# Cross-attention on eight cores: eleven input loads in place of fourteen, and new orders of work for all engines

### What is the reference?

```python
# layer 0: x (4, 1024, 256), ctx (4, 154, 256), weights 256 x 256
q, k, v = left @ Wq, right @ Wk, right @ Wv
attn = softmax(q @ k.T * 256 ** -0.5)
y = attn @ v + left
# layer 1: Q = y, K = V = ctx, H = 16, D_K = 64, weights 256 x 1024
scores = Qh @ Kh.T / sqrt(64) + triu(NEG_INF, k=1)
ctx = softmax(scores) @ Vh
z = y + ctx.reshape(B, Lq, 1024) @ W_O
out = (z - mean(z)) * rsqrt(var(z) + 1e-5) * gamma + beta
```

### What was edited?

Three pairs of loads are joined: `x0` and `x1` become one load `x`, the first layer's value weights `wv0` come in one load with the first half of the key weights `wk0h`, and `mask` comes with the first half of the query weights `wq0h` (the mask came after the value weights before). To be adjacent in SBUF, `wv0` moves from the space of `blocks` to that of `pt`, so the first move into that part of `pt` also waits for the first layer's values. All five orders and the bank lists are new. The operations that change engine:

| from | to | operations |
|---|---|---|
| ScalarE | VectorE | keys_out 0, queries_out 3, values_out 0 and 1, values_tail_out, wq_hi 3, turned_out 15, tail_out 3 |
| ScalarE | GpSimd | wq_hi 0, wo_hi 3 |
| VectorE | GpSimd | ctx_lo, wq_lo 1 and 2, wv_lo 0 and 1, wo_lo 0 |
| VectorE | ScalarE | wq_hi 1, queries_out 2 |
| GpSimd | VectorE | y_lo 0, wq_hi 2, wv_lo 3 |
| GpSimd | ScalarE | wv_hi 2, wo_hi 0 |

```diff
@@ -37,71 +37,69 @@
 TOGETHER = ((0,), (1,), (2, 3))
 SUMS = ((0, 1), (2,), (3,))
 
-PACKED = (("first", KD * D + KD * JZ), ("wq0", KD * D), ("x0", KD * N // 2), ("x1", KD * N // 2), ("wv0", KD * D),
-          ("wk0h", KD * HALF), ("wq0h", KD * HALF), ("wk1h", KD * HALF), ("wv0h", KD * HALF), ("wv1h", KD * HALF),
-          ("mask", J), ("wq1h", KD * HALF), ("wo0h", PAIRS // 2 * D), ("wo1h", PAIRS // 2 * D))
+PACKED = (("first", KD * D + KD * JZ), ("wq0", KD * D), ("x", KD * N), ("wv0_wk0h", KD * D + KD * HALF),
+          ("wq0h_mask", KD * HALF + J), ("wk1h", KD * HALF), ("wv0h", KD * HALF), ("wv1h", KD * HALF),
+          ("wq1h", KD * HALF), ("wo0h", PAIRS // 2 * D), ("wo1h", PAIRS // 2 * D))
 
 ORDERS = {
     "tensor": """
-        warm, keys0 0, keys0 1, mix 0, mix 1, scores0 0, scores0 1, scores0 2, scores0 3, values0_main,
-        values0_tail, turn0 0, turn0 1, turn0 2, turn0 3, keys 0, keys 1, y 0, y 1, keys 2, queries 0,
-        queries 1, scores 0, scores 1, queries 2, scores 2, queries 3, scores 3, scores 4, keys 3, scores 5,
-        queries 4, queries 5, scores 6, scores 7, scores 8, queries 6, scores 9, values_tail, queries 7,
...
+        warm, keys0 0, keys0 1, mix 0, mix 1, scores0 2, scores0 1, scores0 0, scores0 3, values0_main,
+        values0_tail, turn0 0, turn0 1, turn0 2, turn0 3, keys 1, y 0, y 1, keys 0, queries 0, queries 1,
+        scores 0, scores 1, scores 2, queries 3, queries 2, scores 3, scores 4, scores 5, queries 4, keys 3,
+        keys 2, scores 6, queries 5, scores 7, scores 8, scores 9, values_tail, queries 7, queries 6, scores 10,
...
     "scalar": """
-        keys0_out 1, mix_out 0, mix_out 1, exp0 0, exp0 1, exp0 2, exp0 3, values0_main_hi, values0_tail_hi,
-        turn0_main_hi, turn0_tail_hi, keys_out 0, turn0_tail_again, wq_hi 0, y_hi 0, y_hi 1, wv_hi 0, wv_hi 1,
-        keys_out 2, queries_out 1, keys_out 1, wo_hi 1, wv_hi 3, wq_hi 3, exp 0 0, exp 0 1, exp 1 0, exp 1 1,
-        queries_out 3, exp 2 0, exp 2 1, exp 3 0, exp 3 1, exp 4 0, exp 4 1, queries_out 4, keys_out 3,
...
+        keys0_out 1, mix_out 0, mix_out 1, exp0 2, exp0 0, exp0 1, exp0 3, values0_main_hi, values0_tail_hi,
+        wq_hi 1, turn0_main_hi, turn0_tail_hi, turn0_tail_again, wv_hi 1, wv_hi 0, y_hi 0, y_hi 1, wv_hi 3,
+        keys_out 1, queries_out 1, wo_hi 1, wv_hi 2, exp 0 1, exp 0 0, exp 1 1, exp 1 0, queries_out 2, exp 2 0,
+        exp 2 1, exp 3 0, exp 3 1, exp 4 0, exp 4 1, exp 5 0, keys_out 3, keys_out 2, queries_out 4, exp 5 1,
...
     "vector": """
-        ctx_lo, keys0_out 0, max0 0, max0 1, max0 2, max0 3, inverse0 0, inverse0 1, norm0 0, inverse0 2,
-        inverse0 3, norm0 3, norm0 1, norm0 2, values0_main_lo, turn0_main_lo, turn0_tail_lo, values0_tail_lo,
-        wq_hi 1, y_add 0, y_add 1, wq_lo 1, y_lo 1, wv_lo 0, queries_out 0, wv_lo 1, wv_lo 2, wq_lo 2,
-        masked 0 0, max 0 0, masked 0 1, max 0 1, max 1 0, max 1 1, inverse 0, max 2 1, max 2 0, queries_out 2,
...
+        keys0_out 0, max0 2, max0 1, max0 0, inverse0 2, max0 3, inverse0 0, norm0 2, inverse0 1, norm0 0,
+        inverse0 3, norm0 1, values0_main_lo, norm0 3, values0_tail_lo, turn0_main_lo, turn0_tail_lo, y_add 0,
+        y_add 1, y_lo 0, y_lo 1, keys_out 0, wv_lo 3, wq_hi 2, queries_out 0, wq_hi 3, masked 0 1, max 0 1,
+        masked 0 0, max 0 0, max 1 0, max 1 1, inverse 0, max 2 0, max 2 1, queries_out 3, inverse 1, shuffle 0,
...
     "gpsimd": """
-        ctx_hi, wq_lo 0, y_lo 0, wv_hi 2, wq_hi 2, wq_lo 3, wo_hi 0, norm 0, wv_lo 3, norm 1, norm 2, norm 3,
-        norm 4, push 0 1, norm 5, norm 6, norm 7, norm 8, push 1 2, norm 9, norm 10, norm 11, norm 12, norm 13,
-        push 2 3, norm 14, norm 15""",
+        wq_hi 0, ctx_hi, wq_lo 1, ctx_lo, wq_lo 0, wq_lo 2, wv_lo 1, wv_lo 0, wo_hi 3, norm 0, wq_lo 3, norm 1,
+        norm 2, norm 3, norm 4, push 0 1, norm 5, norm 6, norm 7, norm 8, push 1 0, norm 9, norm 10, norm 11,
+        norm 12, wo_lo 0, push 2 1, norm 13, norm 14, norm 15""",
     "sync": """
-        push 0 0, push 0 2, push 0 3, push 1 1, push 1 3, push 1 0, push 2 1, push 2 2, store 2, store 1,
-        store 0, store 3""",
+        push 0 3, push 0 0, push 0 2, push 1 1, push 1 3, push 1 2, push 2 2, push 2 0, store 1, store 0,
+        store 3, store 2""",
 }
...
@@ -180,7 +178,7 @@
 def readers_before(g):
 
     if g == 0:
-        return tuple(("keys", other) for other in range(G))
+        return (("values0_main",), ("values0_tail",), *(("keys", other) for other in range(G)))
     if g == 1:
         return (*(("wv_lo", c) for c in range(4)), ("values_tail",))
     return (("attend", g - 2, len(RANGES[g - 2]) - 1),)
@@ -206,17 +204,18 @@
         def from_early(at, k, n):
             return early[:, at:at + k * n].rearrange("p (k n) -> p k n", k=k)
 
-        wq0_s, wv0_s = (from_early(n * KD * D, KD, D) for n in range(2))
-        keys0, mix = (from_early(KD * (2 * D + n * J), KD, J) for n in range(2))
-        probs0 = from_early(KD * (2 * D + 2 * J), NT, JZ)
+        wq0_s = from_early(0, KD, D)
+        keys0, mix = (from_early(KD * (D + n * J), KD, J) for n in range(2))
+        probs0 = from_early(KD * (D + 2 * J), NT, JZ)
 
         first = sb("first", [P, KD * (D + JZ)])
         wk0_s = first[:, 0:KD * D].rearrange("p (k n) -> p k n", k=KD)
         ctx = first[:, KD * D:].rearrange("p (k n) -> p k n", k=KD)
         x_cols = sb("x_cols", [P, 2, KD, N // 2])
-        wq_raw = sb("wq_raw", [P, 2, KD, HALF])
+        wq_mask = sb("wq_mask", [P, 2 * KD * HALF + J])
+        wq_raw = [wq_mask[:, at:at + KD * HALF].rearrange("p (k n) -> p k n", k=KD) for at in (0, KD * HALF + J)]
+        mask = wq_mask[:, KD * HALF:KD * HALF + J]
         wo_raw = sb("wo_raw", [P, PAIRS, D])
-        mask = sb("mask", [P, J])
         gamma_b = sb("gamma_b", [P, D])
         beta_b = sb("beta_b", [P, D])
 
@@ -238,8 +237,10 @@
 
         pt = sb("pt", [P, 2, BLOCKS, NT, HG + 1, TR])
 
-        wk_s, wv_s = (pt[:, n].rearrange("p b t h n -> p (b t h n)")[:, 0:KD * H * DK]
-                      .rearrange("p (f k n) -> p f k n", f=2, k=KD) for n in range(2))
+        under = [pt[:, n].rearrange("p b t h n -> p (b t h n)") for n in range(2)]
+        wv0_s = under[0][:, 0:KD * D].rearrange("p (k n) -> p k n", k=KD)
+        wk_s, wv_s = (u[:, at:at + KD * H * DK].rearrange("p (f k n) -> p f k n", f=2, k=KD)
+                      for u, at in zip(under, (KD * D, 0)))
         cT = split("cT", [P, PAIRS, N])
 
         centred = x_cols[:, :, :, :].rearrange("p f k n -> p (f k n)").rearrange("p (t d) -> p t d", t=NT)
@@ -271,6 +272,8 @@
 
 
         loaded = {name: sem(name + "_in") for name, _ in PACKED}
+        loaded.update({name: loaded[whole] for name, whole in (("wv0", "wv0_wk0h"), ("wk0h", "wv0_wk0h"),
+                                                               ("wq0h", "wq0h_mask"), ("mask", "wq0h_mask"))})
         affine_in = sem("affine_in")
         out_done = sem("out_done")
         moved = [sem(f"moved{n}") for n in range(len(MOVES))]
@@ -336,9 +339,10 @@
         @block.sync
         def _(sp):
             at = 0
-            into = {"first": first[:, :], "wq0": wq0_s, "x0": x_cols[:, 0], "x1": x_cols[:, 1], "wv0": wv0_s,
-                    "wk0h": wk_s[:, 0], "wk1h": wk_s[:, 1], "wq0h": wq_raw[:, 0], "wq1h": wq_raw[:, 1],
-                    "wv0h": wv_s[:, 0], "wv1h": wv_s[:, 1], "mask": mask[:, :],
+            into = {"first": first[:, :], "wq0": wq0_s, "x": x_cols[:, :, :, :].rearrange("p f k n -> p (f k n)"),
+                    "wv0_wk0h": under[0][:, 0:KD * D + KD * HALF], "wk1h": wk_s[:, 1],
+                    "wq0h_mask": wq_mask[:, 0:KD * HALF + J], "wq1h": wq_raw[1],
+                    "wv0h": wv_s[:, 0], "wv1h": wv_s[:, 1],
                     "wo0h": wo_raw[:, 0:PAIRS // 2, :], "wo1h": wo_raw[:, PAIRS // 2:, :]}
             for name, n in PACKED:
                 src = packed[at:at + P * n].rearrange("(p n) -> p n", p=P)
...
@@ -701,8 +705,7 @@
 
             def y_taken(m):
 
-                dve.wait_ge(loaded["x0"], 16)
-                dve.wait_ge(loaded["x1"], 16)
+                dve.wait_ge(loaded["x"], 16)
                 dve.wait_ge(*done("y", m))
                 dve.tensor_tensor(yT[:, m, :].rearrange("p (f n) -> p f n", f=2),
                                   bank_of("y", m)[:, :].rearrange("p (f n) -> p f n", f=2), x_cols[:, :, m, :], ALU.add)\
...
@@ -976,7 +979,7 @@
                 last.then_inc(made["values0_tail"], 1)
 
             def scores_first(t):
-                pe.wait_ge(loaded[f"x{t // 2}"], 16)
+                pe.wait_ge(loaded["x"], 16)
                 free_bank("scores0", t)
                 cols = slice(t % 2 * P, (t % 2 + 1) * P)
                 for k in range(KD):
@@ -1245,8 +1248,10 @@
         ctxT = np.zeros((P, KD, JZ), np.float32)
         ctxT[:, :, 0:J] = by_rows(ctx[b].T)
         parts = {"first": np.concatenate([wk0.reshape(P, -1), ctxT.reshape(P, -1)], 1), "wq0": wq0,
```

(86 more changed lines are left out.)

### What did one profiled run look like?

How to read it: one execution, slowest core, us unless ns; L and a number is a source line. 1 busy time by engine, 2 the same in 40 slices (tenths; PEclk the granted TensorE clock), 3 DMA queues, 4 the chain that set the end, 5 groups by cost and what they waited for, 6 DMA issues and landing times.

```text
span 79.5 us, 1782 instructions; the slowest of 8 cores (78.1 to 79.5 us)
## 1 busy us (share of the span) xinstructions
PE 70.9 (89%) x534; PEld 52.5 (66%) x534; DVE 55.6 (70%) x134; ACT 50.6 (64%) x186; POOL 37.2 (47%) x61
## 2 busy tenths in 40 slices
PE   4987699999598999999999899999999999999700
PEld 4965485977376678878686663389439533999600
DVE  1030347488999989999999999999419306639970
ACT  6103435857609999999999999999319916402110
POOL 3010000037910789989999899969990000000000
PEclk9999999999999999999999999999999999999999
DMA  1997999999961000001874577345882000000052
GB/s 22 273 176 246 319 338 334 310 294 357 244 85 34 0 0 0 8 0 26 195 209 113 125 160 240 99 111 130 237 272 90 8 0 0 0 0 0 0 198 70
DMA packets 5002, 10.59 MB, mean 133 GB/s; under 512 B 1088, under 2 KB 1984, under 8 KB 4992
## 3 DMA queue, kind: packets, MB, share of 16 engines
q1 hardware_dynamic: 4416, 9.16, 40.7%
q0 software_dynamic: 384, 0.98, 5.0%
q10 hardware_dynamic: 192, 0.33, 1.3%
HBM read 6.01 MB, written 0.52 MB: 82 GB/s over the span
## 4 chain that ended last, share of the span: by engine, by line
PE 59%; ACT 11%; DVE 11%; DMA 10%; issue 4%; SPq 2%; DVEq 0%; ACTq 0%
DMA x_cols<-packed_dram 10%; ACT exps L554 9%; PE bank L1155 9%; PE bank L1103 8%; PE bank L928 5%; PE bank L1142 4%; PE bank L1083 4%; PE bank L1089 4%; PE bank L1168 3%; PE bank L1172 3%; PE bank L1170 3%; PE bank L1086 3%; PE bank L1115 2%; DVE wq_lo L654 2%; PE bank L1054 2%
## 5 line engine op out<-in xcount | busy, mean ns | idle before, releaser
L554 ACT ACTIVATE exps<-bank,neg_max 128x154 f32<-128x154 f32 x64 | 24.5, 428 | 0.3
L385 POOL TENSOR_TENSOR probs<-exps,inv_sums 128x512 f32<-128x512 f32 (+1 forms) x32 | 22.4, 727 | 1.4 <-DVE inv_sums L783 1.4
L554 ACT ACTIVATION_READ_ACCUMULATOR exps<-bank,neg_max 128x1 f32 x64 | 15.6, 244 | 0.0
L777 DVE TENSOR_REDUCE neg_max<-bank 128x2 f32<-128x308 f32 x32 | 13.7, 461 | 0.3
L1103 PE MATMUL bank<-keys,qT 64*128 64x154 f32 x128 | 11.7, 310 | 0.5 <-ACT exps L554 0.3
L1103 PEld LDWEIGHTS bank<-keys,qT 64*128 64x128 f32 x128 | 8.9, 186 | 4.6 <-issue 2.3
L401 POOL TENSOR_TENSOR wq_lo<-wq_raw,wq_hi 128x512 fp32r<-128x512 f32 x2 | 2.6, 1282 | 16.4 <-ACT wq_hi L469 16.4
L793 DVE STREAM_TRANSPOSE blocks<-probs 128x640 f32<-128x640 f32 x12 | 9.8, 827 | 0.1
L1168 PE MATMUL bank<-wo_hi,cT_hi 128*128 128x256 f32 x32 | 9.5, 297 | 0.0
L1172 PE MATMUL bank<-wo_hi,cT_lo 128*128 128x256 f32 x32 | 9.0, 281 | 0.0
L1170 PE MATMUL bank<-wo_lo,cT_hi 128*128 128x256 f32 x32 | 9.0, 280 | 0.0
(11 more groups left out here) (106 smaller groups left out, 131.1 us busy)
## 6 DMA issues: line engine op xcount, KB each, us to landing
pt<-blocks SPq DMA_DIRECT2D x32, 80.0 KB, 2.6
pt<-packed_dram SPq DMA_DIRECT2D x4, 512.0 KB, 11.2
wq_raw<-packed_dram SPq DMA_DIRECT2D x2, 512.0 KB, 11.2
wo_raw<-packed_dram SPq DMA_DIRECT2D x2, 512.0 KB, 13.7
pt<-blocks POOLq DMA_DIRECT2D x12, 80.0 KB, 2.8
blocks<-packed_dram SPq DMA_DIRECT2D x2, 256.0 KB, 6.5
x_cols<-packed_dram SPq DMA_DIRECT2D x2, 256.0 KB, 7.0
out_dram<-yT SPq DMA_DIRECT2D x4, 128.0 KB, 2.1
```

The costliest lines, as they stand in the source:

```text
L385: last = pool.tensor_tensor(dst, exps[:, s % RING, :, start:start + width], inv_sums[:, t, :].unsqueeze(2).broadcast_to([P, HG, width]), A ...
L554: last = act.activation(exps[:, s % RING, q, :], bank_of("scores", s, a)[:, pair * J:(pair + 1) * J], ACT.Exp, bias=neg_max[:, t, h:h + 1] ...
L777: dve.tensor_reduce(neg_max[:, t, a::2], two, AX.X, ALU.max, negate=True).then_inc(made["max"], 1)
```

### How fast was the old version?

| | |
|---|---|
| time, median of 3 runs | 81.94 us (81.47 to 84.3) |
| the profiled execution's own time | 81.39 us |
| its span on the slowest core | 79.5 us (cores 78.1 to 79.5) |
| TensorE, VectorE, ScalarE, GpSimd busy | 70.9, 55.6, 50.6, 37.2 us |
| granted clock in the 40 slices | 9 tenths or more in each |
| DMA moved | 10.59 MB, of which 6.01 MB read from HBM |

### Faster or slower?

Slower: a run takes 2.1% more time than it did.

The changed kernel takes 83.0 us (82.77 to 83.21, 4 runs) and the kernel before 81.7 us in the same comparison: a ratio of 1.0213, with a 95% interval of 1.0151 to 1.0274. A second comparison gave 82.73 against 81.06 us, 1.0206 (1.0128 to 1.0283). The change makes the kernel slower by 1.3 to 1.7 us.

A forecast was written before the change was run, and what follows sets the result against it. Dependent steps until 22 us, and ScalarE's and VectorE's evictions and exponentials from 36 to 45 us, were taken as the bound. Gains of 0.9 + 0.3 = 1.2 us off 81.9 us gave 80.7 us, range 79.4 to 82.6 us.

The forecast's parts named there:

- The splits of y: First stretch, until 22 us: both y splits on VectorE, two times 0.69 us, bring the last of y 1.4 us sooner.
- The joint load of value weights: First layer: value weights landing with 512 KB of key weights delay their product up to 2.9 us, estimated 1 us.
- the rearranged key product: Before y: one of two key products now follows y, moving half of a 2.26 us block out of the way.
- absorbs most: First stretch: moving the key product behind y absorbs most of the value product's delay; 0.5 us given back, net 0.9 us.
- The scores' stretch: From 36 to 45 us: four evictions leave ScalarE, 2.2 us in all, for VectorE; 0.3 us of gain.
- From 52 us on TensorE's work is the same.: End of the kernel, from 52 us: TensorE's work was said to be unchanged; the sum has no term for it.
- The rival: Joint load lands near 14 us, value product 2.9 us later, 1.1 us absorbed, VectorE paces: 83.8 us; slower chance 0.11.

### Why was the prediction wrong?

80.7 us with a range of 79.4 to 82.6 us was forecast, a gain of 1.2 us, and 83.0 us was measured. The main cause is that two loads were made joint. TensorE waited for the whole of x and then again for value weights which now land with the key weights (at 11.3 us instead of 9.3 us in the mean of the cores): 1.3 us of new waiting up to the end of the first layer's value product in one profile, 0.75 us in a second. (Waiting is the length of TensorE's items less their undisturbed length, in the mean of the cores.) With the joint loads alone, under the old orders, the kernel took 81.9 us, 0.9% more than before, and the mean of the cores' spans grew by 0.84 us. With the new orders alone it took 81.5 us, which can't be told from before (0.24 us in the mean span). With both it took 82.73 us against 81.06 us (1.11 us in the mean span).

The loads are not the whole of it. The new orders save about 1.1 us of waiting ahead of the second layer's scores, and by themselves lose about 0.5 us each at the wait for x, at y and in the tail. With both loads still joint and only the sequence of the layer norm's tail and of the stores put back, the kernel took 81.31 us, 1.4 us less than the changed kernel and 0.35% above before. Undoing either load under the new orders left it 0.5 or 0.6% above before. So each of the three undone alone takes back most of the loss. Only 0.5 us of what the tail took back shows in the traces as tail, so how the 1.67 us between 82.73 and 81.06 us is divided between loads and tail stays open. What is shown is that the joint loads alone cost and the new orders alone don't.

**The splits of y.** That both run on VectorE without GpSimd's work at their side was to save 1.4 us. This held, though the 0.69 us it counted for each was that of a subtraction with one input in PSUM: two splits took 1.48 us instead of 1.74 + 1.09 us for the split of a query weight and one of y, and TensorE's waiting between y and the first scores of the second layer fell by 1.1 us, from 2.15 to 1.03 us.

**The joint load of value weights.** The delay of the value product was estimated at 1 us, with 0.5 us left of it behind the rearranged key product. The delay was about that: on the median core 10.39 us became 11.24 us, in the mean of the cores 10.34 us became 11.56 us. That the key product "absorbs most" of it was the step that failed. A key product taken from in front of y to behind it makes y sooner, but it is TensorE's work all the same, 0.94 us, and is done later. In a kernel where TensorE is full from then on, only its waiting counts: y itself came to wait 0.5 us more (0.83 instead of 0.32 us). The new orders with the loads of before show this too (0.87 us), the joint loads under the old orders don't (0.32 us); that one key product is too short to cover the eviction and split of the turned weights is my reading of it. The splits' 1.1 us were so used up: 0.5 us for y, and 0.6 us for the value weights.

**The joint load of x.** The sum had no term for it at all. Before, the first half landed at 7.0 us in the mean, in time for two tiles' scores, and the second at 8.6 us. The changed kernel begins no score before all of x is there, at 8.4 us. It cost 0.7 us of waiting in the profile. That size is not steady: in the four other profiles of kernels with x in one load, x landed at 7.8 to 8.35 us and the wait cost 0.04 to 0.6 us. Nor is it the load's alone, as the new orders with x in halves, which take tile 2 first, wait 0.5 us more than before for the second half. With x in halves and tile 0 first again the kernel took 81.58 us, with the value weights apart 81.73 us. The Trainium skill's page "DMA: Bandwidth & Descriptors", section "Why a DMA increments its semaphore by 16 and not by 1", says that only the full 16 means that all data landed; the trace agrees, as the value product, which reads the first 256 KB of the joint load, starts only behind the load's last increment on each core, at 11.3 us in the mean.

**The scores' stretch.** Taking four evictions from ScalarE, 2.2 us in all, was to gain 0.3 us between 36 and 45 us. The 2.2 us were not in that stretch: in the kernel before (core 6) only one of the three evictions of value rows ran there (0.69 us at 43.59 us), and the one of keys ran at 15.34 us. In the changed kernel ScalarE has four evictions of queries there instead of two. Its busy time in the stretch fell only from 9.00 to 8.83 us, VectorE's was 8.89 of 9.00 us after 8.82 us, and TensorE waited 2.04 instead of 1.74 us from the first scores to the first product with the values (1.97 us in a second profile). The gain of 0.3 us was a loss of 0.2 to 0.3 us.

**"From 52 us on TensorE's work is the same."** That was true of TensorE and missed the tail behind it: 5.02 instead of 4.58 us, as VectorE waits for a root of ScalarE between two tiles' statistics. With the old sequence of the tail put back it is 4.56 us.

**The rival's price.** As the strongest way to the other side, 83.8 us was named, for a joint load that lands near 14 us. The direction was right, and so was the mechanism as far as the value weights go. It landed at 11.3 us, so its own share is smaller. Its chance of 0.11 was set too low: the start of the first product with the key weights gave 2.9 us as a bound, and nothing in the rows spoke for the 1 us that was used, nor for the absorbing. 14.09 us is when that product started, not when its weights were there. The same trace has them landing at 10.9 us in the mean of the cores, and a load joined with them lands at about that time: 10.6 to 11.3 us in five profiles.

**The slowest core.** The rest, about 0.5 us, is how far the slowest core stands above the mean. In the first profile this is seen: on core 6 TensorE sat idle for 1.52 us until x came, and soon its clock was at the lower of its two levels. The busy time by window of that core, with the granted clock as the third figure from the end:

```profile
8.00:10.00 2.00, 0.53 (x3) 0.53 (x4) 0.00 (x0) 0.29 (x1) 0.00 (x0) 0.94 1.01 313
10.00:12.00 2.00, 2.00 (x10) 2.00 (x9) 0.64 (x2) 0.48 (x2) 0.00 (x0) 0.50 0.99 298
12.00:14.00 2.00, 2.00 (x11) 1.92 (x10) 0.84 (x5) 0.94 (x5) 0.62 (x2) 0.70 0.96 325
14.00:16.00 2.00, 2.00 (x20) 1.07 (x19) 1.57 (x8) 1.34 (x5) 0.39 (x1) 1.00 0.98 328
```

At 0.50 (1.2 GHz of 2.4 GHz) the 16 products of the first scores took 4.04 us, on core 0 at full clock 2.37 us: 1.7 us on the core that set the time. By the Trainium skill, "TensorE: Matmul & The Clock Gate", section "What's actually happening", activity releases the throttle; the trace agrees, as the clock is at 1.00 again from 14 us on, with TensorE full since 9.47 us. But core 0 sat idle for 1.67 us at the same place and kept its clock, and one core fell to half clock in the profile of the new orders with the old loads too. In the changed kernel's second profile no core fell in the first layer, and the slowest still stood 0.75 us above the mean. So the clock is not shown to be the cause of this rest, and how often the longer wait brings a fall about was not isolated. That the slowest core adds 0.5 us to the times of the changed kernel is an inference from the spans (1.12 us above the mean instead of 0.55 us, over four and ten executions).

### What carries over to other kernels?

Where TensorE is the bound, judge a new order by TensorE's waiting summed item by item, not by how soon a milestone is reached: work moved behind the milestone still has to be done. Join two loads only if their first readers come at the same time; a saved issue of 0.43 us on the queue is worth little when small, urgent weights then land 1.3 to 2.0 us later with large ones. To price such a load before it is built, look up when its last part lands in the trace of before, not when that part's first reader starts. Count an eviction as gain only in the stretch in which it runs. In a layer norm's tail, where VectorE has no slack, don't put an operation that waits for ScalarE's root ahead of the next tile's statistics.

### What did the runs show of the hardware?

- VectorE next to GpSimd: a subtraction of 128x512 with one input in PSUM took 0.69 us while GpSimd subtracted at the same time (at 17.06 us on core 6 of the changed kernel), as without it (at 14.92 us before). One with both inputs in SBUF took 1.74 and 1.09 us beside GpSimd (at 19.00 and 20.66 us before), and 0.74 us as the mean of two when GpSimd was idle (at 20.68 us in the changed kernel). The Trainium skill's "GPSIMD Engine Reference", section "Specifications", names contention for instructions of VectorE with two SBUF inputs; the trace agrees.
- In all kernels with the new orders VectorE stands still for 0.48 us ahead of the last tile's centring, on a wait for its own result that ended 0.48 us before; in the kernel before, and with the joint loads under the old orders, that gap is 0.10 us. It stayed at 0.48 us with the tail's sequence put back, and the profile names no other releaser. It costs 0.4 us, and its cause is open.
- A joint x of 512 KB landed at 7.8 to 8.4 us in the mean of the cores in five profiles, the second of its halves at 8.0 to 8.6 us in three. Joining the halves did not delay the last byte; what it cost is that nobody may start on the first.
